# A streamed matrix product with row sums: the 84 odd buckets loaded last instead of first

## What was changed

The first chunk of the head is now a full one, and nothing else is loaded ahead of the ring. The 84 buckets become the last load, in two pieces as before, and are multiplied by row. The nine tail chunks ahead of them are all full, where there were eight. The ring still carries 87 chunks, and all chunks of the ring and the tail start 84 buckets earlier in the packed input. The sums gathered until then enter ahead of the sixth tail chunk instead of the fifth, since that place is counted from the end (`TAIL - 5`).

```diff
-HEAD = BUCKETS - BLOCKS * BLOCK
-HEAD_CHUNKS = [HEAD - P, P]
+HEAD = P
+REST = BUCKETS - BLOCKS * BLOCK - HEAD
-TAIL = 9
-RING_CHUNKS = BLOCKS * CHUNKS - TAIL
+TAIL = 10
+RING_CHUNKS = BLOCKS * CHUNKS - (TAIL - 1)
...
-            at = 0
-            for i, n in enumerate(HEAD_CHUNKS):
-                sp.dma_start(head[0:n, i, :], packed[at:at + n, :]).then_inc(head_loaded[i], 16)
-                at += n
+            sp.dma_start(head[:, :], packed[0:HEAD, :]).then_inc(head_loaded, 16)
...
-            src = chunk_source(RING_CHUNKS + TAIL - 1)
+            src = packed[BUCKETS - REST:BUCKETS, :]
             cut = DIM + ROWS // 2
-            sp.dma_start(tail[:, TAIL - 1, 1:1 + cut], src[:, 0:cut]).then_inc(tail_loaded[TAIL - 1], 16)
-            sp.dma_start(tail[:, TAIL - 1, 1 + cut:], src[:, cut:]).then_inc(last_half_loaded, 16)
+            sp.dma_start(tail[0:REST, TAIL - 1, 1:1 + cut], src[:, 0:cut]).then_inc(tail_loaded[TAIL - 1], 16)
+            sp.dma_start(tail[0:REST, TAIL - 1, 1 + cut:], src[:, cut:]).then_inc(last_half_loaded, 16)
...
-            for i, n in enumerate(HEAD_CHUNKS):
-                pe.wait_ge(head_loaded[i], 16)
-                multiply(head[0:n, i, :], start=(i == 0))
+            pe.wait_ge(head_loaded, 16)
+            multiply(head, start=True)
...
-                add_by_row(half, tail[:, TAIL - 1, 1 + DIM:], tail[:, TAIL - 1, 0:1 + DIM], 1 + DIM,
+                add_by_row(half, tail[0:REST, TAIL - 1, 1 + DIM:], tail[0:REST, TAIL - 1, 0:1 + DIM], 1 + DIM,
                            stop=True).then_inc(half_done, 1)
```

More of the change, by code:

```diff
@@ L36 @@
 assert RING_BLOCKS == ROUNDS * SLOTS + 1
-assert 0 < HEAD_CHUNKS[0] <= P and GROUPS == TILES * TILE_GROUPS and RING_CHUNKS % CHUNKS == LANE_CHUNKS
+assert 0 < REST <= P and GROUPS == TILES * TILE_GROUPS and RING_CHUNKS % CHUNKS == LANE_CHUNKS
 def weighted_mean_kernel(nc, packed, out):
@@ L73, in weighted_mean_kernel @@
         ring = sb("ring", [P, SLOTS, CHUNKS, WIDTH])
-        head = sb("head", [P, len(HEAD_CHUNKS), WIDTH])
+        head = sb("head", [P, WIDTH])
         tail = sb("tail", [P, TAIL, WIDTH + 1])
@@ L89, in weighted_mean_kernel @@
         groups = by_row[:, :, 0:TILE_GROUPS * (DIM + 1)].rearrange("p t (h w) -> p t h w", w=DIM + 1)
-        head_loaded = [sem(f"head_loaded{i}") for i in range(len(HEAD_CHUNKS))]
+        head_loaded = sem("head_loaded")
         slot_loaded = [sem(f"slot_loaded{s}") for s in range(SLOTS)]
@@ L218, in _ @@
             dve.wait_ge(sums_cleared, 1)
[L219 to L223, removed]
+            dve.wait_ge(head_loaded, 16)
+            nc.vector.tensor_tensor(lane_acc[:, 0, :], head[:, DIM:], lane_acc[:, 0, :],
+                                    ALU.add).then_inc(head_added, 1)
+            dve.wait_ge(head_added, 1)
             with dve.Fori(0, ROUNDS) as r:
```

## The computation

```python
out = jnp.matmul(inputs, embeddings)         # (512, 12500) x (12500, 64), f32
s = jnp.sum(inputs, axis=-1, keepdims=True)  # sum of each of the 512 rows
out = jnp.where(s > 0, out / s, 0)           # (512, 64)
```

## The kernel as it stood

| | |
|---|---|
| time, median of 3 runs | 81.28 us (80.7 to 81.57) |
| profiled execution, span from first to last instruction | 77.8 us |
| busy in the span: TensorE, VectorE, GpSimd, ScalarE | 68%, 59%, 37%, 3% |
| main DMA queue: packets, share of 16 engines' span | 5858, 91.8% |
| chain that ended last: DMA, TensorE | 65%, 24% |
| granted TensorE clock, mean | 0.999 |

### Its profile

How to read it: one execution, slowest core, us unless ns; L and a number is a source line. 1 busy time by engine, 2 the same in 40 slices (tenths; PEclk the granted TensorE clock), 3 DMA queues, 4 the chain that set the end, 5 groups by cost and what they waited for, 6 DMA issues and landing times.

```text
span 77.8 us, 1377 instructions
## 1 busy us (share of the span) xinstructions
PE 53.0 (68%) x520; PEld 30.1 (39%) x520; DVE 45.5 (59%) x36; ACT 2.2 (3%) x4; POOL 28.4 (37%) x31
## 2 busy tenths in 40 slices
PE   0280999975785595586578569559657798749930
PEld 0110556542352253244235225324423552439820
DVE  4540954774684495476468459548646869880060
ACT  6000000000000000000000000000000000100020
POOL 6100652562363265256246326525624624000000
PEclk9999999999999999999999999999999999999999
DMA  0999999999999999999999999999999999998002
GB/s 17 327 372 408 441 422 422 441 412 422 450 398 441 417 422 441 408 436 408 431 431 408 441 403 436 417 422 436 412 436 379 391 395 388 394 388 289 30 0 67
DMA packets 5860, 28.97 MB, mean 372 GB/s; under 512 B 654, under 2 KB 1166, under 8 KB 3298
## 3 DMA queue, kind: packets, MB, share of 16 engines
q1 hardware_dynamic: 5858, 28.93, 91.8%
HBM read 28.80 MB, written 0.13 MB: 372 GB/s over the span
## 4 chain that ended last, share of the span: by engine, by line
DMA 65%; PE 24%; SPq 4%; issue 1%; DVE 1%; ACT 0%; ACTq 0%; DVEq 0%
DMA ring<-packed_dram 52%; PE products L157 18%; DMA tail<-packed_dram 13%; PE by_row L166 6%; SPq L137 2%; SPq L139 1%; SPq L122 1%; SPq L131 0%; ACT quotient L281 0%; DVE quotient L264 0%; DVE result L258 0%; ACTq L63 0%; DVE positive L252 0%; DVE inverse L254 0%; DVEq L257 0%
## 5 line engine op out<-in xcount | busy, mean ns | idle before, releaser
L157 PE MATMUL products<-ring 128*64 128x256 f32 x348 | 44.6, 402 | 16.4 <-DMA ring<-packed_dram 16.1
L211 DVE TENSOR_TENSOR lane_acc<-ring,lane_acc 128x1536 f32<-128x1536 f32 x21 | 37.0, 1762 | 22.6 <-DMA ring<-packed_dram 22.6
L288 POOL TENSOR_TENSOR pool_acc<-ring,pool_acc 128x512 f32<-128x512 f32 x21 | 26.8, 1277 | 35.9 <-DMA ring<-packed_dram 35.9
L157 PEld LDWEIGHTS products<-ring 128*64 128x64 f32 x348 | 24.1, 143 | 37.2 <-DMA ring<-packed_dram 26.5
L166 PE MATMUL by_row<-tail 128*64 128x65 f32 x144 | 5.6, 227 | 1.2 <-DMA tail<-packed_dram 1.1
L166 PEld LDWEIGHTS by_row<-tail 128*64 128x64 f32 x144 | 4.8, 137 | 1.8 <-DMA tail<-packed_dram 1.4
L157 PE MATMUL products<-head 84*64 84x256 f32 (+1 forms) x8 | 2.2, 661 | 3.4 <-DMA head<-packed_dram 3.3
L252 DVE TENSOR_SCALAR positive<-by_row 128x2 uint32<-128x2 f32 x2 | 0.3, 154 | 4.3 <-PE by_row L166 4.3
L237 DVE TENSOR_TENSOR lane_total<-ring,lane_total 128x512 f32<-128x512 f32 x3 | 2.1, 697 | 0.3
L157 PEld LDWEIGHTS products<-head 84*64 84x64 f32 (+1 forms) x8 | 0.6, 205 | 4.2 <-DMA head<-packed_dram 4.2
L277 ACT COPY turned_in<-products 128x256 f32<-128x256 f32 x1 | 0.4, 372 | 64.6 <-PE products L157 64.6
(11 more groups left out here) (11 smaller groups left out, 2.6 us busy)
## 6 DMA issues: line engine op xcount, KB each, us to landing
ring<-packed_dram SPq DMA_DIRECT2D x20, 1152.0 KB, 8.9
tail<-packed_dram SPq DMA_DIRECT2D x8, 288.0 KB, 10.6
ring<-packed_dram SPq DMA_DIRECT2D x7, 288.0 KB, 7.7
head<-packed_dram SPq DMA_DIRECT2D x1, 288.0 KB, 3.2
head<-packed_dram SPq DMA_DIRECT2D x1, 189.0 KB
tail<-packed_dram SPq DMA_DIRECT2D x1, 160.0 KB, 11.4
tail<-packed_dram SPq DMA_DIRECT2D x1, 128.0 KB, 11.0
out_dram<-result SPq DMA_DIRECT2D x2, 64.0 KB, 1.5
```

What stands on the lines that cost most here:

```text
L157: mm = nc.tensor.matmul(products[DIM * t:DIM * (t + 1), 0:TILE_ROWS], chunk[:, 0:DIM], chunk[:, first:first + TILE_ROWS], start=start, sto ...
L211: nc.vector.tensor_tensor(lane_acc[:, :, :], ring[:, s, 0:LANE_CHUNKS, DIM:], lane_acc[:, :, :], ALU.add).then_inc(block_added, 1)
L288: nc.gpsimd.tensor_tensor(pool_acc[:, :], ring[:, s, LANE_CHUNKS, DIM:], pool_acc[:, :], ALU.add).then_inc(pool_added, 1)
```

## Timing with the edit

Faster: a run takes 1.3% less time than it did.

The change made the kernel faster: 79.37 us median (79.11 to 82.41, 20 runs) against 80.86 us (79.87 to 82.19, 20 runs) for the kernel before, a ratio of 0.9865 (0.9833 to 0.9897). The ratio leaves out executions over 1.5% longer than the quickest one of their kernel; the medians hold all of them. Where the kernel before is spread over 2.3 us, 15 of the 20 runs after lie between 79.11 and 79.56 us. The 81.28 us shown ahead was the median of the first three of these runs and 0.4 us too high.

The account below looks back on a forecast made before the run. The DMA queue was taken to set the pace before the tail, with TensorE nearly in step at the end. A last full chunk landing 0.18 us later, less about 0.15 us for a smoother start, left 81.3 us, range 80.4 to 82.0.

Parts of the forecast that it names:

- The bytes stay the same, so reordering them doesn't shorten the stream.: Before the tail: the DMA queue sets the pace at 400 to 450 GB/s, so moving loads later gives no net gain.
- A smoother start: Start of the stream: one small transfer fewer ahead of the ring, taken as about 0.15 us saved.
- The last full chunk lands two buckets later, 0.18 us.: End: six or no buckets per engine follow the last full chunk instead of eight, at 0.09 us each: +0.18 us.
- a head start of 0.5 us: Start: two engines without 84-bucket work waited one issue, about 0.4 us; the sum subtracts 0.5 from +0.70, about +0.2 us.
- the shorter last transfer itself gains nothing: End: both pieces of the last chunk land within TensorE's 24 matmuls, 0.94 us, so a smaller last piece is hidden.
- 84 buckets go over 14 engines, six each: Start: read from 654 packets under 512 B; two engines get no share and wait one issue, about 0.4 us.
- The named way to faster: The odd first transfer caused the late engines' lag, and up to 1 us returns; faster by over 1% had chance 0.18.
- the named way to slower: Late engines have no share, gain nothing at the start; last full chunk 0.7 us later, 82.0 us; over 1% slower: 0.10.

## Looking back

### Why the prediction was wrong

The forecast was 81.3 us, within 80.4 to 82.0, no change being the likeliest case. Measured were 79.37 us, against 80.86 for the old kernel, 1.35% faster by the ratio.

**The main cause.** Before, two transfers (84 buckets, then a full chunk) were issued ahead of the first block of the ring; after, one. With two, some of the 16 DMA engines fall behind while they fetch the first ring block, and most of that lag is still there 50 us later: in the worst profile of the old kernel the engines were 3.60 us apart at the first block and 2.58 at the 20th, in the new kernel 0.35 and 0.40. With the one head chunk of the new kernel split again into two transfers, and nothing else changed, the kernel took 81.45 us; with the 84 buckets, and so the first transfer, of the old kernel left out, 78.61 us; the old kernel, timed with these two, 81.04 us. In all five profiles with two transfers ahead, the first ring block was ready at 7.80 to 10.36 us; in the three with one, at 6.34 to 7.11 us. A late start doesn't set the time by itself, because the last chunk waits for the one latest engine, and one engine falls behind in the tail anyway (see the last section): with the two head transfers of the old kernel swapped, the block was ready at 8.81 us and the kernel took 79.77.

**"The bytes stay the same, so reordering them doesn't shorten the stream."** This is the step that failed. It holds for the steady part, 425 GB/s in both kernels. It does not hold between 2.0 and 5.5 us, where the old kernel moved 321 and then 374 GB/s and the new one 349 and 424. The early slices of the old page (327, 372 and 408 GB/s) lay before the forecast, and it put almost no price on them.

**"A smoother start" taken as 0.15 us.** This is the same failure as a term of the sum: it was there, had no row behind its size, and was far too small. In the two profiled executions the first ring block is ready 1.39 us earlier, of which 0.56 us are the bytes that moved to the end: 0.83 us instead of 0.15. And the profiled execution of the old kernel was a mild one: in a second profile of it the first ring block came at 10.36 us instead of 7.80, and the span was 80.5 us instead of 77.8. One profile of a loss that varies gives no size for it; the scatter of the measured times (80.7 to 81.57 in three runs) was the hint.

**"The last full chunk lands two buckets later, 0.18 us."** The forecast let the time hang on when the last full chunk lands, two buckets for each engine later than before. That this landing sets the end was right: in the traces it landed at 73.22 us before and 72.94 us after, and VectorE began the division 1.02 and 1.01 us later. Two buckets more lay ahead of it, and it came 0.28 us earlier all the same, so its slowest engine had got back about 0.46 us (0.28 and 0.18) on the way there. For the engines without a share the sum takes a head start of 0.5 us where the text before it has 0.4; with 0.4 the result is 0.3 us and not 0.2. That the shorter last transfer itself gains nothing fits the runs: with the old end and no 84 buckets the kernel ran at 78.61 us, so the old end loses nothing worth mending.

**"84 buckets go over 14 engines, six each; the odd first transfer might have caused the lag of the last ones."** The count was right. The Trainium skill (DMA: Bandwidth & Descriptors, "Why a DMA increments its semaphore by 16 and not by 1") gives the rule: the largest number of engines up to 16 that divides the slowest dimension of both sides, here the 84 buckets, so 14. The trace agrees: 654 packets under 512 B before are 40 x 16 + 14, and 652 after, with two such transfers, are 39 x 16 + 2 x 14. But oddness is not the cause. With 96 buckets in the first transfer, 656 = 41 x 16 small packets, the first ring block was still ready only at 9.86 us. The named way to faster (the odd first transfer caused the lag, and up to 1 us returns) hit the direction and came near the size (1.5 us by the medians, 1.1 by the ratio) with a wrong reason, which is luck: the laggard in the last slices is as late after the change as before (1.45 us behind the other 15 engines at the last full chunk, and 1.33). Nor is it an engine that had no share of the 84 buckets and lagged from then on, as the named way to slower had it: before, the slowest engine was 0.16 us behind the next at the tail chunk that landed by 67.41 us, and 1.49 us behind at the following one.

**Why lost time does not come back.** The DMA engines are busy for 90% or more of every slice of the steady part, and a 9,216-byte packet of the ring takes 347 to 352 ns in the median early and late, so a late engine has no faster pace to catch up with. The Trainium skill (DMA: Bandwidth & Descriptors, Specifications) puts the ceiling of the fabric at 435 GB/s; the trace agrees with a stream close to it: the steady slices average 425 GB/s, though single ones stand at up to 450.

**What stays open.** Why a second transfer ahead of the ring makes engines late is not settled. Two forms show: engines without work (DMA share 0.84 between 3.5 and 5.5 us when 96 buckets were loaded first, 0.91 with the split head chunk) and single slow packets (up to 2,151 ns, where 347 is usual). A later start of the ring isn't among them: with the split head chunk its first packet started at 2.76 us, in the new kernel at 2.80. Whether the smaller rows of the split chunk (1,280 and 1,024 bytes) add to its loss was not tried; the old kernel loses without them. Whether it also matters how the buckets of these transfers are spread, or in which order they go, the runs don't say: the swapped order gave 79.77 us, 0.9847 to 1.0045 of the old kernel's time. How large the gain is depends on which executions of the old kernel are counted, since they spread from 79.87 to 82.19 us.

### What to carry to other kernels

In a kernel that streams at the pace of its DMA engines, look at the first microseconds apart: take the GB/s by windows there and the moment the first large block is ready, and compare it with its bytes at the steady rate. Here a small transfer issued ahead of the first large one cost 1.4 to 2.4 us where its bytes take 0.56, and most of the delay lasted to the end; put odd pieces where nothing stands behind them. When executions of one kernel scatter by some per cent, take a second profile before sizing a loss from the first.

### What the runs showed of the hardware that was not expected

- The same program, profiled twice, had its first ring block ready at 7.80 and at 10.36 us, and spans of 77.8 and 80.5 us.
- In the one profile with the 84 buckets loaded among full chunks of the tail, the stream around them fell to 340 and 296 GB/s in two slices, between 391 and 393. Loaded last, they have nothing behind them to slow.
- In the tail one engine of 16 falls behind, with one transfer ahead of the ring and with two. After the change 15 engines had landed the last full chunk by 71.49 us and the last one at 72.94; before, by 71.89 and 73.22; without the 84 buckets, by 70.55 and 71.92. Shortly before, the trace has a 16,384-byte packet of the instruction queue of about 1.08 us (at 69.63, 67.47 and 69.53 us). That this packet delays the engine is read from the coincidence and was not tried. It would be why a lag of up to about 1.4 us on another engine can stay hidden.
- TensorE's wait of 1.65 us at 70.41 us in the kernel after is not one for that engine. It begins in the middle of a tail chunk that had landed by 69.92 us, the matmul behind it waits for no semaphore, and it ends at 72.06 us, before the next chunk has landed (72.25). In all three profiles with one transfer ahead TensorE stops after its 476th matmul and resumes 1.3 to 1.5 us after the end of the 16,384-byte packet. That it waits for its own instructions is a guess that was not tried. In the kernel after the wait cost nothing, since the next chunk was not there yet.
